# Attention with a per-row top-k search on one core: first probes of the next tile between second and third ones

**Trace summary.** The page is one execution under the profiler, slowest core; times in us unless marked ns, Lnnn a source line. Parts: engine busy times, 40 slices in busy tenths (PEclk is TensorE's granted clock), DMA queues, the critical chain, the costliest instruction groups (busy, mean ns, idle before and its releaser), DMA issues. The chain is left out here.

```text
span 5231.1 us, 86287 instructions
## 1 busy us (share of the span) xinstructions
PE 3948.8 (75%) x22404; PEld 2224.3 (43%) x22404; DVE 3667.2 (70%) x15661; ACT 3189.9 (61%) x5317; POOL 1683.4 (32%) x1119
## 2 busy tenths in 40 slices
PE   6599996777637776787777678767776777677779
PEld 5444443344314443444344434444444344444434
DVE  2233345888778878887888788878887888788811
ACT  1022223787438867886788578857885787588700
POOL 0000002443224434442454244424442443344300
PEclk8799896667556666666567665765666667667789
DMA  2110111001100010001000100010001001100044
GB/s 99 70 68 32 48 49 52 19 18 37 36 11 18 19 48 27 18 23 45 24 18 24 50 24 18 25 45 23 18 28 46 19 18 37 37 23 18 24 155 136
DMA packets 133183, 202.21 MB, mean 39 GB/s; under 512 B 30217, under 2 KB 97429, under 8 KB 128149
## 3 DMA queue, kind: packets, MB, share of 16 engines
q1 hardware_dynamic: 85510, 154.09, 9.0%
q10 hardware_dynamic: 47152, 42.39, 2.3%
HBM read 143.21 MB, written 53.22 MB: 38 GB/s over the span
## 5 line engine op out<-in xcount | busy, mean ns | idle before, releaser
L940 POOL TENSOR_TENSOR near<-side,gap 128x512 f32<-128x512 fp8e4 (+14 forms) x480 | 1070.3, 2247 | 1932.2 <-DVE gap L1362 1225.3
L1128 ACT ACTIVATE junk<-gap,thr 128x512 fp8e4<-128x512 f32 (+14 forms) x960 | 1204.2, 1254 | 288.9 <-DVE thr L1247 216.7
L981 PE MATMUL at_ps_s<-at_kt,at_qt 32*128 32x512 f32 (+3 forms) x2560 | 974.1, 895 | 215.5 <-DVE gap L1224 196.8
L1275 DVE MAX8 cand<-near 128x8 f32<-128x128 f32 (+20 forms) x5280 | 932.5, 253 | 68.8 <-POOL near L940 58.4
L1013 PE MATMUL at_ps_o<-pt,v_sb 128*32 128x128 f32 x8704 | 555.4, 335 | 520.8 <-ACT pt L1112 517.1
L1224 DVE TENSOR_SCALAR_CACHE_REDUCE gap<-at_ps_s 128x1024 f32<-128x1024 f32 (+7 forms) x768 | 670.0, 910 | 259.9 <-PE at_ps_s L988 140.8
L1001 PE MATMUL at_ps_t<-at_id_sb,gap 128*128 128x128 f32 x4352 | 851.6, 340 | 0.0
L1112 ACT ACTIVATE pt<-at_ps_t 128x512 f32<-128x512 f32 x1088 | 633.5, 592 | 329.7 <-PE at_ps_t L1001 328.6
L1128 ACT ACTIVATE side<-gap,thr 128x512 fp8e4<-128x512 f32 (+14 forms) x480 | 601.6, 1253 | 287.2 <-DVE thr L1265 266.2
L1362 DVE SCALAR_TENSOR_TENSOR gap<-gap,cut,exps 128x512 f32<-128x512 f32 (+14 forms) x480 | 654.0, 1416 | 150.2 <-issue 114.9
L1001 PEld LDWEIGHTS at_ps_t<-at_id_sb,gap 128*128 128x128 f32 x4352 | 607.0, 173 | 238.9 <-issue 229.9
(11 more groups left out here) (174 smaller groups left out, 3622.5 us busy)
## 6 DMA issues: line engine op xcount, KB each, us to landing
f_xt<-xt_d SPq DMA_DIRECT2D x128, 512.0 KB
qk_d<-qk SPq DMA_DIRECT2D x16, 1024.0 KB, 6.9
xin<-x SPq DMA_DIRECT2D x16, 512.0 KB, 4.2
xt_d<-xt_all ACTq DMA_DIRECT2D x16, 512.0 KB, 2.6
w_sb<-wqk SPq DMA_DIRECT2D x8, 1024.0 KB, 6.6
at_kt<-qk_d SPq DMA_DIRECT2D x8, 1024.0 KB, 5.1
at_qt<-qk_d SPq DMA_DIRECT2D x128, 64.0 KB, 2.6
y_d<-f_out ACTq DMA_DIRECT2D x128, 64.0 KB, 1.6
```

The lines of the kernel that those rows point to most:

```text
L940: nc.gpsimd.tensor_tensor(near[:, r % 2, 0:n], side[:, r, 0:n], gap_of(s, r, n), ALU.mult).then_inc(near_ready, 1)
L981: mm = pe.matmul(ps_s[:, ch % 2, k:k + w], qt[rows, s % 4], kt[rows, k0 + k:k0 + k + w], start=True, stop=not diagonal, skip_group_check=True)
L1128: nc.scalar.activation(signs, gap_of(s, r, N), ACT.Sign, bias=thr[:, s % NB % 3, r:r + 1], scale=-ODD, accum_out=sums[:, s % 2, n, r:r + 1 ...
L1275: last = V.max(cand[:, r, p], near[:, r % 2, p * N // PARTS:(p + 1) * N // PARTS])
```

**Old kernel.**

- median of 3 runs: 5237.18 us (5236.93 to 5238.6)
- profiled execution: 5232.95 us, span 5231.1 us
- granted TensorE clock, mean: 0.699
- VectorE (DVE): 3667.2 us busy, 70%
- ScalarE (ACT): 3189.9 us busy, 61%
- TensorE (PE) matmul: 3948.8 us busy, 75%
- GpSimd (POOL): 1683.4 us busy, 32%
- probes of first and second kind, L1128 junk: 960 of mean 1254 ns
- third probes, L1128 side: 480 of mean 1253 ns

**Task.**

```python
draft = einsum('bhqd,bhkd->bhqk', qr, kr) + causal          # B=1, 32 heads, 8 key heads, head size 32, S=2048
num_remain = max(min(Sq, 128), Sq - int(Sq * 0.9))          # 204
_, draft_indices = top_k(draft, num_remain)
mask = full(neg).at[..., draft_indices].set(0)
attn = softmax(qr @ kr.T / sqrt(HD) + mask + causal)
out = (attn @ v) @ Wo.T
return x + out + ffn(xn)
```

**Modification.** In ScalarE's step k, the second probes of tile k come first, then three exponentials of k-1 with the middle run of block copies among them, then the four first probes of tile k+1, and then the third probes of k with the last exponential. The counter of finished probes is split in three, one for each kind. VectorE makes the first correction of tile k at the start of its step; it forms the new threshold by one operation per head with two per-row scalars (`tensor_scalar`), and what the second correction needs besides is formed in a new function `prepare`, where the first correction stood.

```diff
@@ -756,7 +756,7 @@
         pool_turns = sem("pool_turns")
         load_turns = sem("load_turns")
         thr_ready = [sem(f"thr_ready{n}") for n in range(3)]
-        probed = sem("probed")
+        probed = [sem(f"probed{n}") for n in range(3)]
         near_ready = sem("near_ready")
         near_read = sem("near_read")
         probe_turns = sem("probe_turns")
@@ -930,7 +930,7 @@
 
                     m = SE * g + plan.search0[s]
                     n = plan.keys[s]
-                    pool.wait_ge(probed, PRIMED + 3 * R * m + 2 * R + r + 1)
+                    pool.wait_ge(probed[2], PRIMED + R * m + r + 1)
                     pool.sem_inc(pool_turns)
                     if r == 0:
                         pool.wait_ge(kept_ready, PRIMED + R * m)
@@ -1111,6 +1111,8 @@
                     act.wait_ge(pv_done, PRIMED + BL * g + (b - 1 if b >= 2 else 0))
                     nc.scalar.activation(pt[:, b % 2], ps_t[:, b % 2], ACT.Copy).then_inc(pt_ready, 1)
 
+                latest = []
+
                 def probe(s, n, r):
                     m = SE * g + plan.search0[s]
                     if r == 0:
@@ -1119,14 +1121,16 @@
                         act.wait_ge(gap_ready, PRIMED + R * NB * g + R * s + r + 1)
                     N = plan.keys[s]
 
-                    act.wait_ge(probed, PRIMED + 3 * R * m + R * n + r)
+                    for sem_of, count in latest:
+                        act.wait_ge(sem_of, PRIMED + count)
+                    latest[:] = [(probed[n], R * m + r + 1)]
                     if n == 2:
                         act.wait_ge(near_ready, PRIMED + R * m)
                     act.sem_inc(probe_turns)
                     signs = side[:, r, 0:N] if n == 2 else junk[:, 0:N]
 
                     nc.scalar.activation(signs, gap_of(s, r, N), ACT.Sign, bias=thr[:, s % NB % 3, r:r + 1], scale=-ODD,
-                                         accum_out=sums[:, s % 2, n, r:r + 1], saturate=False).then_inc(probed, 1)
+                                         accum_out=sums[:, s % 2, n, r:r + 1], saturate=False).then_inc(probed[n], 1)
 
                 def weights(s, r):
                     N = plan.keys[s]
@@ -1163,16 +1167,17 @@
 
                 for k in ks:
                     runs = block_runs(k - 2) if known(k - 2) else [(), (), ()]
-                    here = searched(k)
-                    probes = [[lambda r=r, n=n: probe(k, n, r) for r in range(R)] if here else [] for n in range(3)]
+                    first_probes = [lambda r=r: probe(k + 1, 0, r) for r in range(R)] if searched(k + 1) else []
+                    later = [[lambda r=r, n=n: probe(k, n, r) for r in range(R)] if searched(k) else [] for n in (1, 2)]
+                    probes = [later[0], [], first_probes + later[1]]
                     if known(k - 1):
                         early = R - 1 if plan.search[k - 1] else R
-                        probes[0] += [lambda r=r: weights(k - 1, r) for r in range(early)]
-                        probes[2][1:1] = [lambda r=r: weights(k - 1, r) for r in range(early, R)]
                         if known(k - 2):
-                            at = R if here else 0
-                            probes[0][at:at] = [lambda: copy_share(k - 2)]
+                            probes[0] += [lambda: copy_share(k - 2)]
+                        probes[1] += [lambda r=r: weights(k - 1, r) for r in range(early)]
                         probes[1][2:2] = [lambda: copy_forward(k - 1)]
+                        at = len(first_probes) + 1
+                        probes[2][at:at] = [lambda r=r: weights(k - 1, r) for r in range(early, R)]
                     if known(k - 2):
                         copy_inverse(k - 2)
                     for n in range(3):
@@ -1236,20 +1241,21 @@
                 def better_guess(s, n):
 
                     m = SE * g + plan.search0[s]
-                    dve.wait_ge(probed, PRIMED + 3 * R * m + R * n)
+                    dve.wait_ge(probed[n - 1], PRIMED + R * m + R)
                     if n == 1 and s % NB == 1:
                         dve.wait_ge(guess_in, PRIMED + 16 * g + 16 * (s // NB) + 16)
+                    if n == 1 and s % NB == 2:
+                        dve.wait_ge(thr_ready[2], PRIMED + m)
                     probe_sum, off = sums[:, s % 2, n - 1], plan.keys[s] - 2 * AIM
                     if n == 1:
 
-                        V.tensor_scalar(twice[:, 0], probe_sum, off, None, ALU.add)
-                        step(V.scalar_tensor_tensor(upd[:, 1], probe_sum, off, guess[:, 1, plan.tile[s]], ALU.add, ALU.mult))
-                        V.tensor_tensor(thr[:, s % NB % 3], thr[:, s % NB % 3], upd[:, 1], ALU.add).then_inc(thr_ready[1], 1)
-                        V.tensor_tensor(upd[:, 0], twice[:, 0], twice[:, 0], ALU.mult)
-                        put(V.scalar_tensor_tensor(upd[:, 2], twice[:, 0], -1.0, upd[:, 1], ALU.mult, ALU.mult))
+                        step(V.tensor_scalar(twice[:, 0], probe_sum, off, None, ALU.add))
+                        for r in range(R):
+                            one = slice(r, r + 1)
+                            last = V.tensor_scalar(thr[:, s % NB % 3, one], twice[:, 0, one], guess[:, 1, plan.tile[s], one],
+                                                   thr[:, s % NB % 3, one], ALU.mult, ALU.add)
+                        last.then_inc(thr_ready[1], 1)
                         return
-                    if s % NB == 1:
-                        sync()
 
                     V.tensor_scalar(twice[:, 1], probe_sum, off, None, ALU.add)
                     V.scalar_tensor_tensor(upd[:, 4], probe_sum, off, upd[:, 2], ALU.add, ALU.mult)
@@ -1264,6 +1270,12 @@
                     step(V.tensor_scalar(upd[:, 1], upd[:, 3], LEAST, None, ALU.max))
                     V.tensor_scalar(thr[:, s % NB % 3].bitcast(I32), upd[:, 1].bitcast(I32), -2, None,
                                     ALU.bitwise_and).then_inc(thr_ready[2], 1)
+
+                def prepare(s):
+
+                    step(V.tensor_tensor(upd[:, 1], twice[:, 0], guess[:, 1, plan.tile[s]], ALU.mult))
+                    V.tensor_tensor(upd[:, 0], twice[:, 0], twice[:, 0], ALU.mult)
+                    put(V.scalar_tensor_tensor(upd[:, 2], twice[:, 0], -1.0, upd[:, 1], ALU.mult, ALU.mult))
 
                 def candidates(s, r, between):
 
@@ -1298,7 +1310,7 @@
                     c = cut[:, s % 2]
                     wide = lambda ap: spread(ap.unsqueeze(2), [P, R, WINDOW])
 
-                    dve.wait_ge(probed, PRIMED + 3 * R * m + 3 * R)
+                    dve.wait_ge(probed[2], PRIMED + R * m + R)
                     V.tensor_reduce(small[:, 1], cand[:, :, :, 7], AX, ALU.max)
                     step(V.tensor_scalar(small[:, 0], sums[:, s % 2, 2], 0.5, plan.keys[s] / 2 - KEEP, ALU.mult, ALU.add))
                     V.tensor_scalar(small[:, 2], small[:, 0], -(WINDOW - 1) / 2, None, ALU.add)
@@ -1393,6 +1405,8 @@
                             read_scores(k + 1, piece)
                         del ahead[:n]
 
+                    if here:
+                        better_guess(k, 1)
                     if mine:
                         old = [k - 3] if known(k - 3) else []
 
@@ -1407,7 +1421,7 @@
                         for r in range(R):
                             candidates(k - 1, r, between)
                             if r == 2 and here:
-                                better_guess(k, 1)
+                                prepare(k)
                         assert not ahead
                         rounds(k - 1)
                     else:
@@ -1417,7 +1431,8 @@
                         if known(k + 1):
                             take_max(k + 1)
                         if here:
-                            better_guess(k, 1)
+                            prepare(k)
+                            sync()
                     if mine:
                         settle(k - 1)
                     if here:
```

**Estimate beforehand.** VectorE was taken to set the attention stage's pace, with ScalarE the next limit in wide tiles. 5237.2 - 170.6 (removed wait) + 42 (small operations) + 25 (new waits) = 5133.6 us; predicted 5134 us, range 5075 to 5205.

**Outcome.** Run time went up by 8.7%.

The changed kernel took 5690.8 us (median of 4 runs, 5673.01 to 5701.87) against 5237.06 us before: a ratio of 1.0872, 95% interval 1.0847 to 1.0896. It is 454 us slower, where 103 us faster was forecast.

The account below looks back on a forecast made before the run.

Parts of the forecast that it names:

- The 170.6 us that VectorE waited before the second correction: Attention loop, VectorE idle for a tile's second probes, 67 waits; expected to go nearly whole with first probes one step early.
- ScalarE's work was taken as only moved: ScalarE around wide tiles, busy 28.75 of 34 us against VectorE's 27.17; so it becomes the next limit there.
- 25 us of new waits in wide tiles: Wide tiles, where ScalarE becomes the next limit: 25 us added for the last exponential and the side values.
- the 328.6 us that ScalarE already waited for turned blocks: ScalarE's existing wait for turned blocks, 328.6 us, cited as a reason it becomes the next limit in wide tiles.
- The 42 us for more small VectorE operations: VectorE's step: five operations become eight with one more dependency, about 0.35 us in each of 120 steps, 42 us.
- The way named for a slower end: Four first probes ahead of third ones delay side values, GpSimd's products and VectorE's candidates: 168 us, 5277 us; slower: 0.09.

**Why the prediction was wrong.**

The forecast was 5134 us, faster by 103 us; the kernel took 5690.8 us, slower by 454 us (ratio 1.0872, 1.0847 to 1.0896).

**The main cause is the place of the middle block copies on ScalarE.** These are short copies, 0.6 us each, of blocks of weights that TensorE has turned. They moved from among the second probes to among the exponentials, where only one large operation of the step's middle part stands ahead of them and not four. ScalarE works in order, and TensorE turns the first middle block only when the next tile's scores and the feed-forward products are through, which VectorE's reads pace. That moment hardly moved in a wide step (18.6 us after the start of GpSimd's products before, 19.7 us after), while ScalarE stood ready for the copy at 13.4 us and not at 18.7. So ScalarE stood still, 7.50 us in one wide step against 1.09 us before (and 1.67 us for a threshold), 1259.0 us in all against 328.6, and what it had not done in that time came behind: two more exponentials, the four first probes of the next tile, one third probe and then the last exponential. VectorE waited 496.1 us for the last exponentials, against 12.6 us. With this move alone made in the kernel before (the middle copies, with the one feed-forward copy that stands among them), the time was 5697.2 us (+459 us). With the copies brought forward by one large operation and not three, the cost was 101 us.

In the changed kernel the last run of copies moved too, from among the third probes to among the next tile's first probes, and the prediction didn't name it. With both runs put back the kernel took 5367.6 us (-323 us). How much of that belongs to each run was not separated; counted over the timeline, about 870 of the 1259.0 us stand ahead of copies of the middle run and about 390 ahead of the last run.

Point by point:

- The 170.6 us that VectorE waited before the second correction were to go nearly whole: right. That wait is gone, and the waits of ScalarE for both thresholds fell from 482.9 to 36.0 us. VectorE got 49.2 us of waits for first probes instead, in 9 places.
- ScalarE's work was taken as only moved, with 25 us of new waits in wide tiles: this is the step that failed. Its busy time did stay (3189.9 to 3201.3 us), but the copies have a time before which they can't start. The prediction named the 328.6 us that ScalarE already waited for turned blocks and didn't ask what they become with fewer operations ahead of the copies: 1259.0 us, and 496.1 us of VectorE's waits for the last exponential. Three operations of 1.25 us less ahead in 120 steps are 450 us, near the 459 us measured with the middle run's move alone; the same estimate gives 150 us for one operation, where 101 us were measured.
- The 42 us for more small VectorE operations: the right kind of cost, too small. The four additions with two per-row scalars were taken at 0.08 us apart; they take 0.82 us together in a wide step (98.1 us over 480). VectorE was 85.4 us busier in the changed kernel. The new form alone, in the kernel before, cost 55 us.
- The way named for a slower end was the wrong one: four first probes that delay the side values (the signs of the third probes), and with them GpSimd's products and VectorE's candidates. VectorE's wait for those products didn't grow, it fell; kernel before, then after:

```profile
DVE cand L1275 <- POOL near L940: 58.4, 83, 1.5
```
```profile
DVE cand L1287 <- POOL near L940: 12.3, 33, 0.7
```

- With both runs of copies put back and the first probes still ahead of the third ones, the time is 129 us over before. About 55 us of that are the new correction, if its cost is the same there. The rest goes with a new wait: the first probes wait for GpSimd's gaps (547.0 us on ScalarE, 28.3 before), the middle copies behind them are late, TensorE raises the flag (its sign whether a tile's cut needs a slower search) behind those blocks, and VectorE waits 238.5 us for it against 2.4. Which part of the rest is which was not separated.
- Even so, the removed wait of 170.6 us wasn't a gain in hand: with the copies put back it was still gone, and the wait for the flag, further down the same step, stood in its place.

The form of the correction has its own reason. With both runs of copies put back and the first correction in its old two-input form at the start of the step, the kernel took 5562.1 us, 194 us more than with the one-input form. There the addition of four columns took 2.06 us in the mean (3.05 us beside a GpSimd product of 3.16 us), since it starts just behind a product of GpSimd; the four one-input operations took 0.82 us together at the same place. The Trainium skill, "SBUF — State Buffer", section "SBUF: two separate sides", says that a VectorE operation with two SBUF inputs and a GpSimd operation that reads SBUF contend for a shared port pair, and that whichever starts first holds it for its whole instruction. This trace agrees: 104 of the 120 additions started 0.08 to 0.17 us behind a product, and each of them ended about 0.02 us behind it; the 16 that met no product took 0.16 us.

**What to carry to other kernels.**

When operations are reordered on an engine that works in order, count for each not only its length but when its input exists: a short copy whose source another engine delivers late holds back every long operation behind it, and can cost as much as the work that could have stood ahead of it (here 459 us for three operations of 1.25 us in 120 steps). A wait that stands high in the list of waits may be worth no more than the distance to the next one in the same step; look for what the freed engine meets next (here, with the copies put back, the flag, raised behind the late blocks). Small operations with per-row scalars are to be priced from a row of their own kind, and their place is to be checked against what GpSimd runs at that moment.

**What was not expected of the hardware.**

- An addition of 128x4 elements took up to 3.78 us: 2.06 us in the mean of 120, against 0.16 us in the 16 places where it met no product of GpSimd. In one wide step of the run with the old form at the new place it took 3.51 us (timeline, VectorE):

```profile
2888.95 0.15 DVE L1255 SCALAR_TENSOR_TENSOR upd<-sums,guess 128x4 f32<-128x4 f32 x1
2889.14 3.51 DVE L1256 TENSOR_TENSOR thr<-thr,upd 128x4 f32<-128x4 f32 x1
2892.57 1.21 DVE L1231 TENSOR_SCALAR_CACHE_REDUCE gap<-at_ps_s 128x1024 f32<-128x1024 f32 x1
```

- Four `tensor_scalar` operations of one column with two per-row scalars took 0.82 us together, about 0.2 us each, where independent operations of four columns began 0.08 us apart.
